# Patch embedding of a one-block vision transformer: patches turned and projected in fp32, against channels and patch rows on partitions with a three-pass product

### Which function is being tuned?

```python
patches = img.reshape(B, C, Hp, p, Wp, p).transpose(0, 2, 4, 1, 3, 5).reshape(B, S, C * p * p)
h = einsum('bsk,ek->bse', patches, w) + b            # (64, 196, 768) x (128, 768)
h = h + attention(layernorm(h))                      # 8 heads of 64, softmax over images, causal
h = h + experts(layernorm(h))                        # router on the mean token, top 2, gelu
```

### What was edited?

The images arrive with image group, channel and patch row on the partitions: 48 rows (3 channels x 16 patch rows) for images 0 to 31 on partitions 0 to 47, and the same for images 32 to 63 on partitions 64 to 111. The contraction is split by the 16 patch columns. For each patch column the weights of that column (48 x 128, a copy on either half) stand in the array and the tokens move, 8 or 6 places x 32 images at a time (256 or 192 columns), the two halves of the partitions in alternating instructions and into two PSUM banks. Weights and tokens are each split into a rounded part and its remainder, and the product takes three passes (hi x hi, lo x hi, hi x lo). ScalarE makes the rounded part of the tokens and VectorE the remainder, in quarters of 4 patch columns. The result has the embedding on partitions (`hT`, ScalarE adds the bias there), and two transposes for each duo turn it back. The 28 units of 8 or 6 places are spread over the steps by `quarters_of`. Packing, the six transposes of a tile, their copies and the fp32 projection are gone. The third group of keys goes to another PSUM bank, the places of a duo lie side by side, the experts' weights are loaded later, and the second half of them after the attention stage.

```diff
+def width(u):
+    return NARROW if u % 2 else WIDE
+def first_place(u):
+    return u // 2 * GRID + u % 2 * WIDE
+def quarters_of(n):
+    if n == -3:
+        return [0, 1, 2, 3], []
+    if n in (-4, -2, -1):
+        return [], []
+    if n < 3:
+        return [4 * n + 4, 4 * n + 5, 4 * n + 6, 4 * n + 7], []
+    k, r = divmod(n + 2, 7)
+    base = 16 * k + 4
+    first = [[0, 1, 2], [3], [6, 7], [8, 9], [10, 11], [12, 13], [14, 15]][r]
+    second = [4, 5] if r == 1 else []
+    return [base + m for m in first if base + m < QUARTERS], [base + m for m in second if base + m < QUARTERS]
+STEP_OF = {}
+for _n in range(-4, DUOS + 2):
+    for _slot, _some in enumerate(quarters_of(_n)):
+        for _m in _some:
+            STEP_OF[_m] = (_n, _slot)
+def splits():
+    early, middle, late, lo_middle, lo_late = {}, {}, {}, {}, {}
+    for m in range(QUARTERS):
+        n, slot = STEP_OF[m]
+        if m < 4:
+            early.setdefault(-4, []).append(m)
+            lo_late.setdefault(-4, []).append(m)
+        elif m < 12:
+            middle.setdefault(n, []).append(m)
+            lo_middle.setdefault(n, []).append(m)
+        elif m in (14, 15):
+            early.setdefault(n, []).append(m)
+            lo_middle.setdefault(n, []).append(m)
+        elif slot == 1:
+            early.setdefault(n, []).append(m)
+            lo_late.setdefault(n, []).append(m)
+        else:
+            where = early if STEP_OF[m - 4][0] <= n - 2 else late
+            where.setdefault(n - 1, []).append(m)
+            lo_late.setdefault(n - 1, []).append(m)
+    return early, middle, late, lo_middle, lo_late
+HI_EARLY, HI_MIDDLE, HI_LATE, LO_MIDDLE, LO_LATE = splits()
...
+        x_hi = sb("x_hi", [P, 4, QJ, WIDE * GROUP], F32R, at=one)
+        x_lo = sb("x_lo", [P, 4, QJ, WIDE * GROUP], F32R, at=one)
+        x_wide = sb("x_wide", [P, GROUP, WIDE * PATCH], at=one)
+        x_narrow = sb("x_narrow", [P, GROUP, NARROW * PATCH], at=one)
...
+        hT = sb("hT", [P, GRID, 2, GROUP], at=one)
...
+        embed_ps = bank[0:2]
...
+        kq_ps = [wide[0], wide[1], y_ps, wide[0]]
...
-        def load_x(eng, r, half):
-            for a in range(2):
-                src = x[:, :, bass.ds((2 * r + a) * PATCH, PATCH), half * HALF_W * PATCH:(half + 1) * HALF_W * PATCH]
+        def x_raw(u):
+            return x_narrow if u % 2 else x_wide
+        def load_x(eng, u):
+            r, w = u // 2, first_place(u) % GRID * PATCH
+            for g in range(2):
                 for c in range(CHANNELS):
-                    eng.dma_start(xbuf[a * IMAGES:(a + 1) * IMAGES, half, c * PATCH:(c + 1) * PATCH, :],
-                                  src[:, c, :, :]).then_inc(x_in[half], 16)
+                    row = g * 64 + c * PATCH
+                    eng.dma_start(x_raw(u)[row:row + PATCH, :, :],
...
-                if b.k % HALF_W == HALF_W - 1 and more(b):
-                    sp.wait_ge(packed, b.count(4, 4))
-                    load_x(sp, next_strip(b), 1)
-            steps(sp, step)
+                if real(n - 1):
+                    save_h1(n - 1)
+                for m in LO_MIDDLE.get(n, []) + LO_LATE.get(n, []):
+                    if m % 4 == 3 and m // 4 + 2 < UNITS:
+                        sp.wait_ge(x_lo_done, m + 1)
+                        load_x(sp, m // 4 + 2)
+                if n == 6:
+                    load_mlp()
+                    sp.dma_start(router_sb[:, :], router_w).then_inc(mlp_w_in, 16)
+                    sp.dma_start(part_sb[:, :], part_w).then_inc(mlp_w_in, 16)
...
+            def split_x(m):
+                u, q = m // 4, m % 4
+                if q == 0:
+                    act.wait_ge(x_in[u % 2], X_DMAS * (u // 2 + 1))
+                if m < 4:
+                    act.wait_ge(tw_lo_done, 4)
+                until(act, embedded, m - 3)
+                act.activation(x_hi[0:SPAN, m % 4, :, 0:width(u) * GROUP].rearrange("p j (w b) -> p j w b", b=GROUP),
+                               x_raw(u)[0:SPAN, :, :].rearrange("p b (w j) -> p j w b", j=PATCH)[:, QJ * q:QJ * (q + 1), :, :],
+                               ACT.Copy).then_inc(x_hi_done, 1)
+            def take_h(u):
+                act.wait_ge(embedded, 4 * u + 4)
+                until(act, h0_ready, duos_before(u))
+                if u == 0:
+                    act.wait_ge(bias_in, 16)
+                w = first_place(u) % GRID
+                for g in range(2):
+                    act.activation(hT[:, w:w + width(u), g, :],
+                                   embed_ps[g][:, 0:width(u) * GROUP].rearrange("p (w b) -> p w b", b=GROUP),
+                                   ACT.Identity, bias=tok_bias[:, 0:1]).then_inc(hT_done, 1)
...
-            def take_x(m, e, h):
-                act.wait_ge(xT_ready, m.count(4, 2 * e + h + 1))
-                until(act, proj_ready, m.count(2, e - 1))
-                act.activation(xT[:, e, 3 * h:3 * h + 3, :], xT_ps[h][:, 0:3 * P].rearrange("p (k t) -> p k t", t=P),
-                               ACT.Copy).then_inc(xT_done, 1)
...
             def step(n):
-                emb, key, prev, last = n.plus(2), n.plus(1), n.plus(-1), n.plus(-2)
-                if emb.real():
-                    take_x(emb, 0, 0)
-                    take_x(emb, 0, 1)
-                if n.real():
+                early, late = HI_EARLY.get(n, []), HI_LATE.get(n, [])
+                for m in early[0:1]:
+                    split_x(m)
+                if real(n):
                     take_vw(n, 0, 0)
                     exponent(n, 0)
                     take_vw(n, 0, 1)
+                for m in early[1:]:
+                    split_x(m)
+                if real(n):
                     take_vw(n, 1, 0)
                     exponent(n, 1)
                     take_vw(n, 1, 1)
-                if key.real():
-                    take_z(key)
-                if last.real():
-                    take_z2(last)
-                if emb.real():
-                    take_x(emb, 1, 0)
-                    take_x(emb, 1, 1)
-                if n.real():
+                for m in HI_MIDDLE.get(n, []):
+                    split_x(m)
+                if real(n + 1):
+                    take_z(n + 1)
+                if real(n - 2):
+                    take_z2(n - 2)
+                for m in quarters_of(n)[0]:
+                    if m % 4 == 3:
+                        take_h(m // 4)
+                for m in late[0:1]:
+                    split_x(m)
+                if n == -2:
+                    prepare()
+                if real(n + 1):
+                    for i in range(PAIRS):
+                        take_kq(n + 1, i)
+                for m in late[1:]:
+                    split_x(m)
+                if real(n):
                     take_p(n, 0)
-                if key.real():
-                    for i in range(PAIRS):
-                        take_kq(key, i)
-                if n.real():
                     take_p(n, 1)
-                if emb.real() or prev.real():
+                if real(n + 2) or real(n - 1):
                     guess_rstd(n)
             def step_and_split(n):
                 step(n)
-                if not n.looped() and n.k == DUOS - 3:
+                if n == DUOS - 3:
                     act.wait_ge(mlp_w_in, MLP_DMAS * 16)
-                    act.wait_ge(packed, 2 * TILES)
-                    act.activation(w1_hi[:, 0, :], w1_raw[:, 0, :], ACT.Copy).then_inc(w_hi_done, 1)
-                if not n.looped() and n.k == DUOS - 2:
-                    act.activation(w2_hi[:, 0:HT, :], w2_raw[:, 0:HT, :], ACT.Copy).then_inc(w_hi_done, 1)
-            steps(act, step_and_split)
+                    act.wait_ge(embedded, QUARTERS)
+                    act.activation(w1_hi[:, 0, :], w1_raw[:, :], ACT.Copy).then_inc(w_hi_done, 1)
+                if n == DUOS - 2:
+                    act.activation(w2_hi[:, 0:HT, :], w2_raw[:, :, :], ACT.Copy).then_inc(w_hi_done, 1)
...
+            def prepare():
+                pe.wait_ge(attn_w_in, 4 * 16)
+                for t in range(PAIRS):
+                    mm = pe.transpose(bank[2][:, t * P:(t + 1) * P], wo_raw[:, t * P:(t + 1) * P], ident[:, :])
                 mm.then_inc(prep_pe, 1)
-            pe.wait_ge(attn_w_in, 4 * 16)
-            for t in range(PAIRS):
...
-            def turn_x(m, e, h):
-                pe.wait_ge(packed, m.count(4, 2 * e + h + 1))
-                until(pe, xT_done, m.count(4, 2 * e + h - 1))
-                for k in range(3):
-                    row = (3 * h + k) * ROWS8
-                    mm = pe.transpose(xT_ps[h][:, k * P:(k + 1) * P],
-                                      patch[:, e, row:row + ROWS8, :].rearrange("p r c -> p (r c)"), ident[:, :])
-                mm.then_inc(xT_ready, 1)
-            def project(m, e):
-                if e == 0:
-                    until(pe, h0_done, m.count(2, 0))
-                for h in range(HALVES):
```

(262 more changed lines are left out.)

309 lines of the change are left out of this document (138 added, 171 removed).

### What does the profiler show before the change?

How to read it: one execution, slowest core, us unless ns; L and a number is a source line. 1 busy time by engine, 2 the same in 40 slices (tenths; PEclk the granted TensorE clock), 3 DMA queues, 4 the chain that set the end, 5 groups by cost and what they waited for, 6 DMA issues and landing times.

```text
span 1129.5 us, 23706 instructions
## 1 busy us (share of the span) xinstructions
PE 1085.9 (96%) x7935; PEld 863.1 (76%) x7935; DVE 787.3 (70%) x2227; ACT 723.1 (64%) x1573; POOL 232.1 (21%) x255
## 2 busy tenths in 40 slices
PE   3899999999999999999999999999589999999998
PEld 3677777777777777777777777776389999999997
DVE  1566667666676666766667777777668888888887
ACT  1465665656656566565665656656468888888885
POOL 2122222222222222222222222222300000000000
PEclk9999999999999999999999999999889999999999
DMA  9760616062415332451426051000001111111111
GB/s 180 144 108 6 108 26 92 11 103 46 73 33 85 63 52 48 71 84 30 74 45 105 14 91 24 10 11 10 24 11 43 49 44 43 43 43 43 43 43 46
DMA packets 114622, 62.77 MB, mean 56 GB/s; under 512 B 90939, under 2 KB 114264, under 8 KB 114520
## 3 DMA queue, kind: packets, MB, share of 16 engines
q1 hardware_dynamic: 114232, 60.98, 29.9%
q10 hardware_dynamic: 288, 0.46, 0.2%
HBM read 48.58 MB, written 12.85 MB: 54 GB/s over the span
## 4 chain that ended last, share of the span: by engine, by line
PE 93%; DVE 3%; SPq 1%; DMA 1%; ACT 1%; POOL 0%; issue 0%; DVEq 0%; ACTq 0%
PE bank L784 14%; PE bank L694 12%; PE bank L742 12%; PE bank L696 11%; PE bank L695 11%; PE bank L795 8%; PE bank L814 7%; PE bank L731 6%; PE bank L911 4%; PE bank L802 4%; PE bank L754 2%; PE bank L925 1%; SPq L288 1%; PE bank L759 1%; DMA xbuf<-in_x 1%; DVE newt L975 0%
## 5 line engine op out<-in xcount | busy, mean ns | idle before, releaser
L467 POOL TENSOR_TENSOR sm<-sm,smax 128x512 f32<-128x512 f32 x98 | 102.1, 1042 | 536.7 <-DVE smax L1018 536.7
L552 ACT ACTIVATE vw<-bank 128x512 f32<-128x512 f32 x196 | 115.2, 588 | 147.5 <-PE bank L784 147.5
L784 PE MATMUL bank<-vo,zT 128*64 128x512 f32 x784 | 185.1, 592 | 0.4 <-ACT vw L552 0.4
L560 ACT ACTIVATE kq<-bank 128x512 f32<-128x512 f32 x196 | 117.3, 599 | 105.8 <-PE bank L696 94.4
L645 ACT ACTIVATE g<-bank,b_col 128x392 f32<-128x392 f32 x256 | 150.5, 588 | 53.6 <-PE bank L696 44.2
L1015 DVE TENSOR_TENSOR sm<-bank,mask 128x512 f32<-128x512 f32 x98 | 67.4, 688 | 146.3 <-PE bank L795 146.2
L742 PE MATMUL bank<-twT,xT 128*128 128x128 f32 x1176 | 150.7, 278 | 0.3 <-ACT xT L545 0.3
L1191 DVE TENSOR_TENSOR g_lo<-g,g_hi 128x392 fp32r<-128x392 f32 x192 | 108.6, 566 | 54.1 <-ACT g_hi L653 51.4
L742 PEld LDWEIGHTS bank<-twT,xT 128*128 128x128 f32 x1176 | 139.4, 192 | 2.1 <-ACT xT L545 0.5
L814 PEld LDWEIGHTS bank<-vw,pT 128*64 128x64 f32 x1568 | 92.2, 137 | 55.0 <-issue 54.4
L694 PE MATMUL bank<-zT_hi,qk_hi 128*128 128x256 f32 x392 | 120.5, 307 | 1.4 <-DVE zT_lo L1066 1.4
(11 more groups left out here) (135 smaller groups left out, 2137.2 us busy)
## 6 DMA issues: line engine op xcount, KB each, us to landing
xbuf<-in_x SPq DMA_DIRECT2D x84, 448.0 KB, 9.9
h_dram<-h SPq DMA_DIRECT2D x98, 64.0 KB, 2.1
h_in<-h_dram SPq DMA_DIRECT2D x64, 98.0 KB
out<-o_sb SPq DMA_DIRECT2D x64, 98.0 KB
w_raw<-in_L_ffn_W SPq DMA_DIRECT2D x2, 511.5 KB
w_raw<-in_L_ffn_W SPq DMA_DIRECT2D x2, 448.0 KB
tw_raw<-in_L_tok_w ACTq DMA_DIRECT2D x1, 384.0 KB, 3.8
wq_raw<-in_L_attn_Wq SPq DMA_DIRECT2D x1, 256.0 KB, 4.4
```

The costliest lines, as they stand in the source:

```text
L552: act.activation(vw[:, e, a, :, :], wide[a][:, :].rearrange("p (t f) -> p t f", f=D), ACT.Copy).then_inc(vw_done, 1)
L560: act.activation(kq[:, 2 * i:2 * i + 2, :, :], wide[i % 2][:, :].rearrange("p (h a t) -> p h a t", a=2, t=P), ACT.Copy).then_inc(kq_done, 1)
L784: mm = pe.matmul(wide[a][q * IMAGES:(q + 1) * IMAGES, :], lhs, vo[:, q, :, :], start=True, stop=True)
```

### What were the times without the change?

| what | value |
| --- | --- |
| time, median of 3 runs | 1131.76 us (1130.44 to 1133.33) |
| the profiled execution: its time, its span | 1131.19 us, 1129.5 us |
| TensorE matmul busy | 1085.9 us, 96% of the span |
| TensorE weight loads busy (they overlap matmuls) | 863.1 us, 76% |
| VectorE, ScalarE, GpSimd busy | 787.3, 723.1, 232.1 us (70%, 64%, 21%) |
| chain that ended last | TensorE 93%, VectorE 3% |
| DMA engines, mean rate over the span | 56 GB/s |
| granted TensorE clock | 0.988 of full speed |

### What was predicted before the run?

The prediction took TensorE to bound the attention stage: 196 us removed against 152 us added, 44 us less, with a few us lost to waits, giving 1092 us, range 1065 to 1170.

### Faster or slower?

New time over old: 1.0765, so slower.

The changed kernel takes 1218.94 us (median of 4 runs, 1215.64 to 1220.05) against 1131.87 us: a ratio of 1.0765, with a 95% interval of 1.0746 to 1.0784. It is 87 us slower. The profiled execution has a span of 1213.9 us.

A forecast was written before the change was run, and what follows sets the result against it.

The forecast's parts named there:

- the forecast gain: Attention stage: 196 us taken from TensorE's order, 152 us added, 44 us less than before.
- The step that failed: Attention stage: TensorE sets the time, busy for all 150 us (VectorE 98, ScalarE 92), so what is removed is saved.
- The condition: Attention stage: the saving on TensorE holds as long as the other engines keep up.
- a few us: Waits from VectorE and ScalarE, each with roughly 0.5 us more a step; they were said to have room.
- The sum: TensorE's order over 49 duos: 196 us removed; 1344 pairs x 0.105 + 11 = 152 us added.
- A split of some 900 elements: Token splits on VectorE and ScalarE: 112 added, about 1.1 us each, from 566 ns for 392 elements.
- the two halves of the rows run side by side: New embedding on TensorE: passes on both row halves overlap as column halves do, giving 152 us added; the sum hangs on it.
- the danger named as the strongest: New embedding: products or weight loads of the halves go one after the other, 293 us, about 1229 us; slower overall 0.28.
- The sign that the forecast gave for it: Products with 64 output columns take 592 ns each, yet eight take 1.72 us, 0.215 us apiece.
- A pair: New embedding: one pass on each row half, 224 columns on average, 0.105 us; 1344 of them.
- the 11 us of transposes: The two transposes back after the new embedding: 0.22 us a duo, 11 us in all.
- the 196 us that were removed: Old embedding on TensorE: twelve transposes (0.66 us) and six fp32 products (1.34 us), counted twice, 4.0 us a duo, 49 duos.

The follow-up runs named there:

- the kernel without the two waits: Changed kernel with the first softmax transpose back ahead of the keys and splits of 32 elements after the first unit: 1134.38 us, ratio 1.0031.
- splits of almost nothing: Changed kernel with each split after the first unit cut to 32 elements of a row, order unchanged: 1182.33 us in a single execution.

### Why was the prediction wrong?

The forecast was 1092 us, 40 us faster; the kernel takes 1218.94 us, 87 us slower than before. Two causes, both outside the new matrix product, account for nearly all of the 87 us. First, the change also moved a softmax transpose: the two of a step, which share one PSUM bank, were put next to each other, and TensorE waits 0.83 us a step while ScalarE copies the first one out. With that order alone put back the changed kernel took 1177.28 us, 42 us less. Second, the splits of the tokens read the image strip in steps of a whole image row and take about 2 us each, which holds TensorE in the first steps and, later, mostly in one step of seven (20.2 us, against 17.0 us for another with as much of the embedding). With the same splits reading in the order of memory (which puts the tokens in a wrong order) it took 1185.13 us, 34 us less. With both, the order put back and the splits read in the order of memory, it took 1143.29 us, 76 us less: the two add. With the order put back and splits of only 32 elements it took 1134.38 us, 85 us less, and what is left is within 0.3% of before. So even without the waits the forecast gain is missing; that part of the miss lies in the size of TensorE's gain and in the beginning, below.

Point by point:

- The step that failed: the forecast took it that TensorE sets the time and that what is taken from it is saved as long as the others keep up. That was so in the kernel before, where TensorE was busy for 150.0 of 150 us; after, it was busy for 140.2 of 150 us in mid-run. The condition was named and then priced at "a few us", with 0.5 us more work a step on VectorE and ScalarE. Over seven steps in mid-run VectorE's work grew by 2.9 us a step and ScalarE's by 2.6, and taking the two waits out gave 85 us back. The clearest single sign: between 60 and 850 us TensorE waited 46 times, 40.8 us in all, for ScalarE's copy of the first softmax transpose.
- The sum counted what is removed and added, not what only changes its place, so the moved transpose was put at nothing. The diff showed both softmax transposes behind the keys, the second waiting for ScalarE's copy of the first out of their common bank. That it is the order and not the new embedding is shown on the old kernel: with this order alone it took 1201.08 us, 69 us more, through the same 0.83 us a step and a second wait that the old projection has there.
- A split of some 900 elements was priced at about 1.1 us, from a VectorE subtraction of 392 elements (566 ns; in proportion that would be 1.3 us). For reads in order the price was about right: 1024 elements then take 1.05 us on ScalarE and 1.21 us on VectorE (medians), 768 take 0.83 and 0.95 us. As written 1024 take 2.03 and 1.97 us, because they are read in steps: each element lies 512 bytes from the one before (384 in the narrow units). The row that was used had unit steps, and the access pattern in the diff had not. The Trainium skill, page "SBUF — State Buffer", in the note on cachelines under "Door 1: The DMA port swizzle", says that successive accesses within one 16-byte line run at full bandwidth and that each crossing to a new line pays a penalty. The trace agrees: here every element is on a line of its own, and the price is 1.9 times on ScalarE and 1.6 times on VectorE.
- That the two halves of the rows run side by side was right. 72 passes take 4.19 us, 0.058 us each, where one full-height pass of 256 columns takes 0.12 us. The Trainium skill, page "TensorE: Matmul & The Clock Gate", Part 3, section "The mechanism", says that products on different groups of rows overlap in the array; the trace agrees. So the danger named as the strongest, halves one after the other for 1229 us, did not come; that its time lies near the measured one is chance. With nothing to wait for the kernel with this product is at 1134.38 us. The sign that the forecast gave for it, products with half the output columns that last 592 ns and yet come every 215 ns, is weak by itself, since every product's record is longer than its step (0.28 against 0.12 us for a pass of the keys). Another row of the same trace carries it: an instruction of the old projection, in fp32 too, took 0.112 us for 128 columns, so 512 one after the other would take some 0.45 us (an estimate), not 0.215.
- The size of TensorE's gain was too high. A pair, one pass on each half of the rows, was put at 0.105 us, in proportion to its 224 columns; a pair of 192 columns took 0.113 us and one of 256 took 0.118 us, so the narrow one saves little. Over 1344 pairs that is about 155 us, with the 11 us of transposes 166 us instead of 152, and 30 us less than the 196 us that were removed instead of 44. In the kernel without the two waits the steady steps show less than that, 1.9 us in seven steps, or 13 us in 49. Of the 2.4 us that are missing in seven steps, 1.5 us are TensorE's wait for the last copy of the keys ahead of the scores; the rest was not taken apart.
- The beginning was not in the sum. In the kernel without the two waits the first three steps, which hold 4 quarters (of 4 patch columns) each, still take 25.7, 19.1 and 17.6 us, against 16.0, 15.7 and 15.7 before: 15 us, and they begin 5 us later. The granted clock fell to the lower of its two levels (1.2 GHz) in stretches that each followed a wait of TensorE: from 17 to 31 us (idle for 11.7 us, for the first splits), from 41 to 47 us (idle for 3.4 us) and from 58 to 71 us (idle for 2.2 us). In the last of these 96 passes took 10.56 us; as many of the same width took 5.6 us in the third step, at full clock. An estimate of the parts takes the third step, with TensorE busy for 17.35 us at full clock, as the work of four quarters: 5 us of the 15 are then the added work, 7 us the lower clock and 3 us idle time. In the changed kernel, with a clock of 0.71, 0.83 and 0.86 in these steps, the same estimate gives 5, 14 and 16 of the 35 us that they lost: the clock nearly doubled the price of the waits there.

### What carries over to other kernels?

When a diff moves instructions, list for every buffer who fills it and who empties it in the new order: two users of one PSUM bank that come to stand next to each other put the other engine's copy between them, and here that cost 42 us of a change meant for another place. Price a copy by a row with the same step between elements, not only with the same count. And where one engine is busy for all of the time, see first whether the engines that must feed it get longer instructions in the middle of their order: their share of busy time (81% and 74% in mid-run here) does not show the steps in which they are late.

### What did the runs show of the hardware?

- Reading with a step of 512 bytes made the same 112x1024 split take 2.03 instead of 1.05 us on ScalarE (medians), and 1.97 instead of 1.21 us on VectorE.
- Passes on the two halves of the array's rows run in pairs at 0.113 us (192 columns) and 0.118 us (256 columns); with a load of 128 standing columns for each pass, fewer moving columns hardly made a pair shorter. That the loads set this was not tried.
- GpSimd's multiplication of the softmax (128x512) has a mean of 1619 ns beside the splits on VectorE, and 1076 ns before. The median stayed at 1045 ns: some grow, up to 3753 ns (before: 1159). GpSimd was busy for 286.6 us in the changed kernel, 259.5 us with splits read in order, and 231.0 us with splits of almost nothing (before: 232.1 us). It was hardly on the path here (1% of the chain that ended last).
- After waits of TensorE the granted clock fell to 0.50 of full speed (1.2 GHz). From 58 to 71 us of the kernel without the two waits 96 passes of 192 columns took 10.56 us, against 5.6 us at full clock.
